# Flamingo block on one core: projections in three fp16 products, x1 in three buffers, reordered small work

## The chip, the cores and the metric

The kernel runs on one core of one Trainium2 chip. The metric is the device time of one execution in microseconds (us); lower is better. The timed runs before the change gave a median of 1494.22 us over 3 runs (1488.73 to 1495.89).

## The reference, cut to what matters

There are 32 batches of 256 tokens with 256 channels. The first part is gated cross-attention with 16 heads of 16 channels; the second is a top-2 mixture of 8 experts with a fixed capacity of 1280 tokens for each expert.

```python
q = _split_heads(query @ Wq + bq, B, S)        # query = layernorm(x)
k = _split_heads(key @ Wk + bk, B, S)          # key = value = ctx
v = _split_heads(value @ Wv + bv, B, S)
score = jnp.einsum('bhqd,bhkd->bhqk', q, k) / np.sqrt(HEAD_DIM)
weights = jax.nn.softmax(score, axis=-1)
attn = jnp.einsum('bhqk,bhkd->bhqd', weights, v)
...
x = x + jnp.tanh(g_xattn[0]) * (out @ Wo + bo)
x = x + jnp.tanh(g_ffn[0]) * experts(layernorm(x))   # router: top 2 of 8, silu(g) * u, down
```

All inputs and outputs are float32. The four projections that the change touches are `query @ Wq`, `key @ Wk`, `value @ Wv` and `out @ Wo`. For each batch each of them is 256x256 times 256x256.

## The kernel before, in words

The program is written out by hand. Every engine has its own instruction list, and semaphores tie the lists together. The attention part (`attention`) is a software pipeline over batches: step i of 37 works on several batches at once. A step makes q and k of batch i, row maxima and v of batch i-1, probabilities and the product with v of batch i-2, the reciprocals of the row sums of batch i-3, the output projection and x1 of batch i-4, the second layernorm's result and the router logits of batch i-5, and it prepares z, the normed x, of batch i+1 and its q projection. Each step has 8 ticks, t = 0 to 7, one for each pair of heads, and the same order of ticks holds on TensorE (PE), ScalarE (ACT) and VectorE (DVE).

In each tick PE runs `key_scores(t)` into `ps_k` (L547) and `scores(t)` into `ps_s` (L532). ACT takes `ps_k` through exp into `pT` (L718), DVE takes row maxima of `ps_s` (L879). The next tick's two products wait for these two readers, as each of the two PSUM tensors has one buffer. Around them stand, by tick:

- t=0: PE transposes maxima and runs `p_v(3)`; ACT adds the bias to q (L699), ahead of the exp, and writes z2 (`zr`, L681) after it; DVE casts q to its high half `qh` (L886).
- t=1: PE projects K (L590); DVE takes the moments of x (L855).
- t=2: PE runs `p_v(0)` and transposes z2; ACT issues the two DMAs of the row sums (`rsum`, L733) and then adds the bias to k; DVE casts `kh`.
- t=3: PE projects V (L605), once k has been read out of `ps_p`, which all four projections share.
- t=4: DVE writes `va`, v plus its bias (L899).
- t=5: PE computes router logits and projects O (L628).
- t=6: PE runs `p_v(2)` and transposes z; ACT copies the transpose to `zT` (L708); DVE computes `x1` (L912) and then the reciprocals `rec` (L920).
- t=7: PE projects Q (L643) for batch i+1. It first waits for `zT` and for `x1`, which reads O out of `ps_p`.

Operands of the four projections are float32 tiles, and each projection is 4 calls of `matmul` that the trace records as 8 instructions. Scores use fp16 already: q and k are split into a high and a low half, and SP's DMAs stack them to the partitions of `qa` and `ka` (L310, 12 DMAs a step). `x1` is one buffer. Its writer at L912 waits until the output DMA of the batch before has read it (`x1_out`), and that DMA is issued by SP in the same step.

SP issues nearly every DMA, strictly in order: x of batch i+2, 4 stacks of `qh`, 2 of `ql`, the context tile `cT` of batch i+1, the row sums `den`, 4 moves inside `u`, 4 stacks of `kh`, the output rows of x1, the rows of z2, 2 stacks of `kl`, `xr` (x again), the reciprocals `rinv` to memory, a wait for their arrival, and their broadcast `rb` back. GpSimd (POOL) makes the low halves `ql` and `kl`, `an` (attention output times reciprocals), `xb`, and the small arithmetic of the two layernorms.

The expert part (`experts`) follows, with fp16 high and low halves in three products for each matrix, and isn't touched.

Of the kernel before, what the change touches and what calls it, by code (L numbers as in the profile page):

```python
# [62 lines left out]
ROUTE_STEP = B + 2  # L63
GROUPS = ((0, TC * (ROUTE_STEP - LAG_E)), (TC * (ROUTE_STEP - LAG_E), T))
# [4 lines left out]
def due(n):  # L69

    return not isinstance(n, int) or n > 0
# [47 lines left out]
def attention(nc, dram, wsel, wts, ident, raw):  # L119
# [4 lines left out]
    with ExitStack() as es:  # L124
# [14 lines left out]
        rt_sb = sb("rt_sb", [P, KC, E])  # L139
        bq_raw = sb("bq_raw", [P, KC])  # L140
# [7 lines left out]
        g_tanh = sb("g_tanh", [P, 1])  # L148
        descend = sb("descend", [P, E])
# [14 lines left out]
        zT = sb("zT", [P, KC, S])  # L164
        cT = sb("cT", [P, NBUF, KC, S])
        q32 = sb("q32", [P, KC, S])
# [10 lines left out]
        va = sb("va", [P, NBUF, TC, KC, HM, 2 * HD])  # L177
# [12 lines left out]
        x1 = sb("x1", [P, TC, D])  # L190
# [31 lines left out]
        gate_ready = sem("gate_ready")  # L222
        waited = sem("waited")
# [7 lines left out]
        c_in = [sem(f"c_in{n}") for n in range(NBUF)]  # L231
        st1_done = sem("st1_done")
# [50 lines left out]
        DVE_CONSTS = 3  # L283
# [12 lines left out]
        def _(sp):  # L296
            sp.dma_start(xt[:, 0, :, :], token_rows(x, 0, D)).then_inc(x_in[0], 16)
            for dst, src in ((wq_sb, dram["wq"]), (wk_sb, dram["wk"]), (wv_sb, dram["wv"]), (wo_sb, dram["wo"]),
                             (rt_sb, dram["router"])):
                sp.dma_start(dst[:], src.rearrange("(c p) n -> p c n", p=P)).then_inc(const_in, 16)  # L300
# [11 lines left out]
            def step(i, r, turn):  # L312
# [51 lines left out]
                if active(i, LAG_E):  # L364
# [4 lines left out]
                    sp.dma_start(token_rows(out, b, D), x1[:]).then_inc(x1_out, 16)  # L369
# [3 lines left out]
                if active(i, 0):  # L373
# [3 lines left out]
                    stack(ka[r], 2, kl, k_stack)  # L377
                if active(i, LAG_D - 1):
# [5 lines left out]
                if active(i, LAG_C + 1):  # L384
# [3 lines left out]
                    sp.wait_ge(rec_done, b + 1)  # L388
                    alone(sp)
                    if due(b):  # L390
                        sp.wait_ge(rb_in, 16 * b)
                    alone(sp)
                    sp.dma_start(rinv.rearrange("(p n) -> p n", p=P), rec[:]).then_inc(rec_out, 16)
# [1262 lines left out]
```

## Time and profile before

| what | value |
| --- | --- |
| median of the timed runs | 1494.22 us |
| the profiled execution: its own time | 1488.54 us |
| the profiled execution: span, first to last instruction | 1486.8 us |
| PE busy | 1304.6 us, 88% of the span |
| DVE busy | 917.5 us, 62% |
| ACT busy | 695.3 us, 47% |
| POOL busy | 472.0 us, 32% |
| DMA bytes, mean rate | 131.76 MB, 89 GB/s |

Attention takes some 660 us from the span's start; routing and the threshold search lie between about 660 and 800 us; the experts run from there to the end. A matmul's record reaches from its start to its modelled end, so records of matmuls overlap, and busy PE is not PE at its peak. The clock column is the granted TensorE clock as a share of full speed.

### The profile page before, as it was taken

How to read it: one execution, taken by the hardware profiler on the slowest of the kernel's cores; microseconds unless marked ns; L12 is line 12 of the kernel's file. 1: busy time of each engine (PE TensorE's matmuls, PEld its weight loads, DVE VectorE, ACT ScalarE, POOL GpSimd, SP SyncE). 2: the span in 40 equal slices, each digit the busy share in tenths (PEclk: the TensorE clock that was granted, in tenths of full speed). 3: DMA queues.
4: the chain of work that ended last, by engine and by line, in shares of the span. 5: the costliest groups of instructions: out<-in, count | busy, mean ns of one | idle time of the engine just before them, and what ended most of it. 6: DMA issues, size and time to landing. Idle time of an engine off the chain costs nothing.

```text
span 1486.8 us, 33672 instructions
## 1 busy us (share of the span) xinstructions
PE 1304.6 (88%) x12245; PEld 989.7 (67%) x12245; DVE 917.5 (62%) x1571; ACT 695.3 (47%) x1128; POOL 472.0 (32%) x581
## 2 busy tenths in 40 slices
PE   3899999999999999975124999999999999999995
PEld 2455555666656656533013889898888889898884
DVE  1676676777767767744676757476655757476342
ACT  1476766777767777752201433343333433343231
POOL 4133333333333333312101233333333333233322
PEclk9999999999999999986556999999999999999998
DMA  3244444444444444434300223223331323212211
GB/s 99 74 114 119 124 123 135 135 130 133 133 121 136 136 127 122 113 106 132 96 28 22 80 62 90 66 58 90 61 94 31 87 61 93 62 30 34 41 23 22
DMA packets 157545, 131.76 MB, mean 89 GB/s; under 512 B 33792, under 2 KB 144256, under 8 KB 157440
## 3 DMA queue, kind: packets, MB, share of 16 engines
q1 hardware_dynamic: 140928, 108.20, 25.6%
q0 software_dynamic: 15360, 21.31, 8.8%
q8 instruction: 74, 1.21, 0.3%
q10 hardware_dynamic: 1152, 0.79, 0.2%
q14 instruction: 31, 0.25, 0.1%
HBM read 71.64 MB, written 28.97 MB: 68 GB/s over the span
## 4 chain that ended last, share of the span: by engine, by line
PE 44%; DVE 4%; DMA 1%; issue 1%; POOL 0%; ACT 0%; POOLq 0%; DVEq 0%; PEldq 0%
PE ps_g L1298 14%; PE ps_u L1298 14%; PE ps_y L1312 14%; DVE junk L1418 2%; PE ps_z L1282 1%; DMA out_rows<-y,sidx 1%; PE ps_i L1265 1%; DVE hot L1506 1%; DVE cand L1441 0%; DVE inc L1436 0%; DVE wl L1430 0%; PE ps_i L1232 0%; DMA wflat<-wsel 0%; DMA got<-rows,gidx 0%; DMA wall<-wflat 0%
## 5 line engine op out<-in xcount | busy, mean ns | idle before, releaser
L879 DVE TENSOR_REDUCE mx<-ps_s 128x4 f32<-128x1024 f32 x256 | 311.5, 1217 | 145.5 <-PE ps_s L532 144.8
L718 ACT ACTIVATE pT<-ps_k 128x1024 f32<-128x1024 f32 x256 | 260.6, 1018 | 106.3 <-PE ps_k L547 106.2
L1387 ACT ACTIVATE sg<-ps_g 128x512 f32<-128x512 f32 x160 | 95.5, 597 | 402.3 <-PE ps_u L1298 402.3
L1575 DVE SCALAR_TENSOR_TENSOR hs<-ps_u,sg 128x512 f32<-128x512 f32 x160 | 109.5, 688 | 260.7 <-ACT sg L1387 260.7
L1203 POOL DMA_INDIRECT out_rows<-y,sidx x80 | 135.3, 1692 | 419.7 <-DVE y L1561 205.6
L1298 PE MATMUL ps_g<-zh,wh 128*128 128x256 f16 x640 | 174.9, 273 | 5.1 <-issue 2.1
L1312 PE MATMUL ps_y<-wh,hh 128*128 128x256 f16 x640 | 174.5, 273 | 2.8 <-DVE hl L1552 2.8
L1298 PE MATMUL ps_g<-zh,wl 128*128 128x256 f16 x640 | 175.0, 273 | 0.0
L1298 PE MATMUL ps_g<-zl,wh 128*128 128x256 f16 x640 | 174.9, 273 | 0.0
L1298 PE MATMUL ps_u<-zh,wh 128*128 128x256 f16 x640 | 174.6, 273 | 0.0
L1298 PE MATMUL ps_u<-zl,wh 128*128 128x256 f16 x640 | 174.5, 273 | 0.0
L1298 PE MATMUL ps_u<-zh,wl 128*128 128x256 f16 x640 | 174.5, 273 | 0.0
L1312 PE MATMUL ps_y<-wh,hl 128*128 128x256 f16 x640 | 174.4, 273 | 0.0
L1312 PE MATMUL ps_y<-wl,hh 128*128 128x256 f16 x640 | 174.4, 273 | 0.0
L561 PE MATMUL ps_v<-pT,va 128*32 128x256 f32 x2048 | 139.7, 391 | 1.1 <-ACT pT L718 1.1
L1187 POOL DMA_INDIRECT got<-rows,gidx x80 | 89.6, 1120 | 114.3 <-DVE sidx L1523 75.1
L547 PE MATMUL ps_k<-qa,ka 49*128 49x256 f16 x1024 | 101.8, 278 | 11.7 <-ACT pT L718 10.7
L1552 DVE TENSOR_TENSOR hl<-hs,hh 128x512 f16<-128x512 f32 x160 | 109.4, 684 | 2.3
L485 POOL TENSOR_TENSOR ve<-mv,eps_sb 128x2 f32<-128x2 f32 x32 | 6.2, 194 | 321.1 <-DVE mv L931 321.1
L1376 ACT CAST hh<-hs 128x512 f16<-128x512 f32 x160 | 98.0, 613 | 20.8 <-DVE hs L1575 20.7
L532 PE MATMUL ps_s<-ka,qa 48*128 48x256 f16 x1024 | 98.8, 270 | 8.6 <-DVE mx L879 5.8
L547 PEld LDWEIGHTS ps_k<-qa,ka 49*128 49x128 f16 x1024 | 29.4, 94 | 95.9 <-issue 49.1
(175 smaller groups left out, 2397.5 us busy)
## 6 DMA issues: line engine op xcount, KB each, us to landing
xt<-in_x SPq DMA_DIRECT2D x32, 256.0 KB, 4.4
cT<-in_ctx SPq DMA_DIRECT2D x32, 256.0 KB, 2.8
qa<-qh SPq DMA_DIRECT2D x128, 64.0 KB, 3.0
ka<-kh SPq DMA_DIRECT2D x128, 64.0 KB, 2.5
xr<-in_x SPq DMA_DIRECT2D x32, 256.0 KB, 2.8
rb<-rinv SPq DMA_DIRECT2D x32, 256.0 KB
out_rows<-x SPq DMA_DIRECT2D x32, 256.0 KB, 2.3
rows<-zr SPq DMA_DIRECT2D x32, 256.0 KB, 2.5
```

The lines of the kernel that those rows point to most:

```text
L532: last = nc.tensor.matmul(ps_s[:, a * 512 + c * S:a * 512 + (c + 1) * S], qa[rB][lo:lo + KROWS, t, c * P:(c + 1) * P], ka[rB][lo:lo + KROW ...
L547: last = nc.tensor.matmul(ps_k[:, a * 512 + c * S:a * 512 + (c + 1) * S], ka[rC][lo:lo + KROWS + 1, t, c * P:(c + 1) * P], qa[rC][lo:lo + ...
L561: last = nc.tensor.matmul(ps_v[g // 2][32 * j:32 * j + 32, (g % 2) * S:(g % 2 + 1) * S], va[:, rr, c, g % 2, value_slot(s), :], pT[:, (s / ...
L718: nc.scalar.activation(pT[:, t % NPT, :, :, :].rearrange("p a c q -> p (a c q)"), ps_k[:], ACT.Exp, scale=SM_SCALE / M_SCALE).then_inc(p_d ...
L879: nc.vector.tensor_reduce(mx[:, t // 4, :, :, t % 4].rearrange("p c a -> p a c"), ps_s[:].rearrange("p (a c k) -> p a c k", a=KC, c=TC), A ...
L1203: nc.gpsimd.indirect_dma_start(out=out_rows, out_offset=bass.IndirectOffsetOnAxis(ap=sidx[ep][:, t:t + 1], axis=0), in_=y[par][:, c, :], i ...
L1298: last = nc.tensor.matmul(bank[:, h * CS:(h + 1) * CS], w[:, a:a + P], zz[:, c, :], start=(k == 0), stop=(k == len(terms) - 1))
L1312: last = nc.tensor.matmul(ps_y[par][:, c * D:(c + 1) * D], hx[:, f, c * P:(c + 1) * P], w[:, a:a + D], start=(k == 0), stop=(k == len(term ...
L1376: nc.scalar.copy(hh[par][:, 2 * m:2 * m + 2, :], hs[m % 2][:]).then_inc(hh_done, 1)
L1387: nc.scalar.activation(sg[m % 2][:], ps_g[m % 2][:].rearrange("p (c q) -> p c q", c=2), ACT.Silu, scale=1.0 / (Z_SCALE * W_SCALE)).then_in ...
L1552: nc.vector.tensor_tensor(hl[par][:, 2 * m:2 * m + 2, :], hs[m % 2][:], hh[par][:, 2 * m:2 * m + 2, :], ALU.subtract).then_inc(hl_done, 1)
L1575: nc.vector.scalar_tensor_tensor(out=hs[m % 2][:], in0=ps_u[m % 2][:].rearrange("p (c q) -> p c q", c=2), scalar=H_SCALE / (Z_SCALE * W_SC ...
```

## The change

The weights of the four projections are multiplied by 64 and split once, at the start, into a high fp16 part (ACT) and a low fp16 part (DVE). The activations z, context and `an` are split in each step: z and context are multiplied by 16, `an` comes out 16 times larger since the ones in `va` are set to 1/16. Each float32 projection (4 calls) becomes 12 fp16 matmuls: high by high, high by low, low by high for each pair of blocks. Readers of `ps_p` scale the result back.

New instructions of a step: ACT `ch` (t=1) and `anh` (t=3), and `zTh` in the place of `zT` (t=6); DVE `cl` (t=3) and `zTl` (t=6); POOL `anl` between `kl` and `xb`. `x1` has three buffers, so that its writer waits for the output DMA of three batches before. The reciprocals move from DVE's t=6 to t=5. PE's transposes of z move ahead of `p_v(2)`. SP loads the context two batches ahead instead of one, and `xr` is issued between `rinv` and the wait for it. `va` has its two inner axes swapped, and its writer becomes one scalar_tensor_tensor for each half.

```diff
@@ constants and tiles
+PW_SCALE = 64.0
+PA_SCALE = 16.0
+P_SCALE = PW_SCALE * PA_SCALE
...
-        zT = sb("zT", [P, KC, S])
+        zTh = sb("zTh", [P, KC, S], F16)
+        zTl = sb("zTl", [P, KC, S], F16)
+        ch = [sb(f"ch{n}", [P, KC, S], F16) for n in range(NBUF)]
+        cl = [sb(f"cl{n}", [P, KC, S], F16) for n in range(NBUF)]
-        va = sb("va", [P, NBUF, TC, KC, HM, 2 * HD])
+        va = sb("va", [P, NBUF, KC, TC, HM, 2 * HD])
-        x1 = sb("x1", [P, TC, D])
+        x1 = [sb(f"x1_{n}", [P, TC, D]) for n in range(NBUF)]
@@ sync
-                if active(i, -1):
-                    if due(i - 1):
-                        sp.wait_ge(p_mm, uses(i - 1, P_USES, P_V) + 1)
+                if active(i, -2):
+                    if due(i):
+                        sp.wait_ge(cl_done, i)
                     alone(sp)
-                    sp.dma_start(cT[:, (r + 1) % NBUF, :, :], token_rows(ctx_t, i + 1, S)).then_inc(c_in[(r + 1) % NBUF], 16)
+                    sp.dma_start(cT[:, (r + 2) % NBUF, :, :], token_rows(ctx_t, i + 2, S)).then_inc(c_in[(r + 2) % NBUF], 16)
...
                     sp.dma_start(rinv.rearrange("(p n) -> p n", p=P), rec[:]).then_inc(rec_out, 16)
+                if active(i, LAG_D - 1):
+                    b = i - LAG_D + 1
+                    if due(b):
+                        sp.wait_ge(xb_done, b)
+                    alone(sp)
+                    sp.dma_start(xr[:], token_rows(x, b, D)).then_inc(xr_in, 16)
...
                     sp.wait_ge(rec_out, 16 * (b + 1))
@@ gpsimd, after kl and ahead of xb
+                if active(i, LAG_D):
+                    pool.wait_ge(anh_done, i - LAG_D + 1)
+                    nc.gpsimd.tensor_tensor(anl[:], an[:], anh[:], ALU.subtract).then_inc(anl_done, 1)
@@ tensor: one of the four projections, and the transposes
+            def terms(high, low, act_high, act_low):
+                return ((high, act_high), (high, act_low), (low, act_high))
...
                         for m in range(KC):
                             for c in range(KC):
-                                last = nc.tensor.matmul(ps_p[:, m * S:(m + 1) * S], wk_sb[:, c, m * P:(m + 1) * P],
-                                                        cT[:, r, c, :], start=(c == 0), stop=(c == KC - 1))
+                                for n, (w, v) in enumerate(terms(wkh, wkl, ch[r], cl[r])):
+                                    last = nc.tensor.matmul(ps_p[:, m * S:(m + 1) * S], w[:, c, m * P:(m + 1) * P],
+                                                            v[:, c, :], start=(c == 0 and n == 0),
+                                                            stop=(c == KC - 1 and n == 2))
...
-                    if t == 6 and active(i, LAG_C):
-                        p_v(2, bC, rC)
                     if t == 6 and active(i, -1):
                         pe.wait_ge(z_done, i + 2)
                         free(x_out, X_USES, X_Z)
                         transposes(z).then_inc(x_mm, 1)
+                    if t == 6 and active(i, LAG_C):
+                        p_v(2, bC, rC)
@@ scalar
+            for high, full in ((wqh, wq_sb), (wkh, wk_sb), (wvh, wv_sb), (woh, wo_sb)):
+                nc.scalar.activation(high[:], full[:], ACT.Copy, scale=PW_SCALE).then_inc(split_high, 1)
...
+                    if t == 1 and active(i, -1):
+                        act.wait_ge(c_in[r1], 16 * (turn1 + 1))
+                        if active(i, 0) and due(i - 1):
+                            act.wait_ge(p_mm, uses(i - 1, P_USES, P_V) + 1)
+                        nc.scalar.activation(ch[r1][:], cT[:, r1, :, :], ACT.Copy, scale=PA_SCALE).then_inc(ch_done, 1)
...
+                    if t == 3 and active(i, LAG_D):
+                        act.wait_ge(an_done, i - LAG_D + 1)
+                        if due(i - LAG_D):
+                            act.wait_ge(p_mm, uses(i - 1, P_USES, P_O) + 1)
+                        nc.scalar.copy(anh[:], an[:]).then_inc(anh_done, 1)
...
-                        from_x(zT, X_Z, p_mm, uses(i - 1, P_USES, P_Q) + 1 if active(i, 0) else 0)
+                        act.wait_ge(x_mm, uses(i, X_USES, X_Z) + 1)
+                        if active(i, 0):
+                            act.wait_ge(p_mm, uses(i - 1, P_USES, P_Q) + 1)
+                        nc.scalar.activation(zTh[:], ps_x[:].rearrange("p (c q) -> p c q", c=KC), ACT.Copy,
+                                             scale=PA_SCALE).then_inc(zTh_done, 1)
@@ vector
+            for low, high, full in ((wql, wqh, wq_sb), (wkl, wkh, wk_sb), (wvl, wvh, wv_sb), (wol, woh, wo_sb)):
+                nc.vector.scalar_tensor_tensor(out=low[:], in0=full[:], scalar=PW_SCALE, in1=high[:], op0=ALU.mult,
+                                               op1=ALU.subtract).then_inc(split_low, 1)
...
+                    if t == 3 and active(i, -1):
+                        dve.wait_ge(ch_done, i + 2)
+                        nc.vector.scalar_tensor_tensor(out=cl[r1][:], in0=cT[:, r1, :, :], scalar=PA_SCALE, in1=ch[r1][:],
+                                                       op0=ALU.mult, op1=ALU.subtract).then_inc(cl_done, 1)
...
-                        if due(bD):
-                            dve.wait_ge(x1_out, 16 * bD)
-                            dve.wait_ge(z2_done, bD)
+                        if due(bD - 2):
+                            dve.wait_ge(x1_out, 16 * (bD - 2))
+                            dve.wait_ge(z2_done, bD - 2)
...
-                    if t == 6 and active(i, LAG_C + 1):
+                    if t == 5 and active(i, LAG_C + 1):
                         b = i - LAG_C - 1
                         dve.wait_ge(den_in, 16 * (b + 1))
...
+                    if t == 6 and active(i, -1):
+                        dve.wait_ge(zTh_done, i + 2)
+                        if active(i, 0):
+                            dve.wait_ge(p_mm, uses(i - 1, P_USES, P_Q) + 1)
+                        nc.vector.scalar_tensor_tensor(out=zTl[:], in0=ps_x[:].rearrange("p (c q) -> p c q", c=KC),
+                                                       scalar=PA_SCALE, in1=zTh[:], op0=ALU.mult,
+                                                       op1=ALU.subtract).then_inc(x_out, 1)
```

## Rows read from the trace of the kernel before

**Rows 1.** Busy time by stage: span, PE, PEld, DVE, ACT, POOL, clock, DMA share, GB/s
```profile
300.00:400.00 100.00, 98.23 (x935) 61.58 (x938) 70.15 (x112) 71.40 (x120) 35.87 (x60) 1.00 0.48 132
```

**Rows 2.** Waits between 100 and 580 us: total us, times, longest us
```profile
DVE x L912 <- DMA out_rows<-x: 18.1, 22, 1.9
...
SPq L293 <- DMA rinv<-rec: 37.6, 24, 1.9
SPq L293 <- DMA rsum<-u: 17.9, 21, 1.5
```

**Rows 3.** Timeline: K projections of batches 5, 6, 15 and 31; start, us
```profile
108.00 1.99 PE L590 MATMUL ps_p<-cT,wk_sb 128*128 128x256 f32 x8
...
130.24 1.99 PE L590 MATMUL ps_p<-cT,wk_sb 128*128 128x256 f32 x8
...
309.87 1.99 PE L590 MATMUL ps_p<-cT,wk_sb 128*128 128x256 f32 x8
...
621.97 1.99 PE L590 MATMUL ps_p<-cT,wk_sb 128*128 128x256 f32 x8
```

**Rows 4.** Timeline of PE and its weight loads, one step from 309.87 us
```profile
311.79 0.11 PEld L547 LDWEIGHTS ps_k<-qa,ka 49*128 49x128 f16 x4 [0.33 <-ACT pT L718]
...
314.51 1.99 PE L605 MATMUL ps_p<-wv_sb,cT 128*128 128x256 f32 x8
...
319.76 1.97 PE L628 MATMUL ps_p<-wo_sb,an 128*128 128x256 f32 x8
...
321.66 0.39 PE L547 MATMUL ps_k<-qa,ka 49*128 49x256 f16 x4
...
324.61 1.99 PE L643 MATMUL ps_p<-zT,wq_sb 128*128 128x256 f32 x8 [0.20 <-DVE x L912]
...
328.52 0.11 PEld L547 LDWEIGHTS ps_k<-qa,ka 49*128 49x128 f16 x4 [0.54 <-ACT pT L718]
```

**Rows 5.** Timeline of ACT, its DMA queue and DVE in the same step
```profile
310.39 1.00 ACT L718 ACTIVATE pT<-ps_k 128x1024 f32<-128x1024 f32 x1
...
312.31 1.14 ACTq L733 DMA_DIRECT2D rsum<-u  x2
...
313.62 0.84 ACT L699 ACTIVATE k<-ps_p,bk_sb 128x256 f32<-128x256 f32 x2 [0.37 <-issue]
...
323.78 0.75 DVE L912 SCALAR_TENSOR_TENSOR x<-ps_p,g_tanh,xb 128x512 f32<-128x512 f32 x1 [0.24 <-DMA out_rows<-x]
...
326.72 0.84 ACT L699 ACTIVATE q<-ps_p,bq_sb 128x256 f32<-128x256 f32 x2 [1.31 <-PE ps_p L643]
```

**Rows 6.** Timeline of SP's DMA queue in the same step, and its stacks' landing
```profile
309.95 2.66 SPq L310 DMA_DIRECT2D qa<-qh  x4
...
322.71 1.23 SPq L310 DMA_DIRECT2D ka<-kl  x2
...
327.09 0.68 SPq L396 DMA_DIRECT2D rb<-rinv  x1
...
DMA to landing us min/median/max: 2.4/2.5/2.6
```

**Rows 7.** What the added operations cost elsewhere: chain, groups; mean ns after the busy us
```profile
825.14 5.24 PE ps_y L1312 x48
...
L1430 DVE SCALAR_TENSOR_TENSOR wl<-raw,wh 128x512 f16<-128x512 f32 x12 | 8.2, 683 | 0.0
...
L1364 ACT ACTIVATE zh<-ps_z 128x512 f16<-128x512 f32 x7 | 4.2, 598 | 75.0 <-PE ps_z L1282 75.0
...
L471 POOL TENSOR_TENSOR kl<-k,kh 128x512 f16<-128x512 f32 x32 | 37.0, 1156 | 13.4 <-DVE kh L893 13.3
...
L879 DVE TENSOR_REDUCE mx<-ps_s 128x4 f32<-128x1024 f32 x256 | 311.5, 1217 | 145.5 <-PE ps_s L532 144.8
```

**Rows 8.** Q projection after a 1.8 us pause; duration ns of POOL's power
```profile
124.31 3.44 PE L643 MATMUL ps_p<-zT,wq_sb 128*128 128x256 f32 x8 [1.82 <-DVE x L912]
...
L436 POOL TENSOR_TENSOR rs<-ve,mhalf x32: 683/690/967, 14.7 to 605.0; 128x2 f32<-128x2 f32 x32
```

More of the change, by code:

```diff
@@ L189, in attention @@
         an = sb("an", [P, KC, S])
-        x1 = sb("x1", [P, TC, D])
+        anh = sb("anh", [P, KC, S], F16)
+        anl = sb("anl", [P, KC, S], F16)
+        x1 = [sb(f"x1_{n}", [P, TC, D]) for n in range(NBUF)]
         st2 = sb("st2", [P, TC, 6])
@@ L377, in step @@
                     stack(ka[r], 2, kl, k_stack)
+                if active(i, LAG_C + 1):
+                    b = i - LAG_C - 1
+                    rr, _ = lagged(r, turn, LAG_C + 1)
+                    sp.wait_ge(rec_done, b + 1)
+                    alone(sp)
+                    if due(b):
+                        sp.wait_ge(rb_in, 16 * b)
+                    alone(sp)
+                    sp.dma_start(rinv.rearrange("(p n) -> p n", p=P), rec[:]).then_inc(rec_out, 16)
                 if active(i, LAG_D - 1):
@@ L604, in step @@
                             for kc in range(KC):
[L605 to L606 removed]
+                                for n, (v, w) in enumerate(terms(ch[rB], cl[rB], wvh, wvl)):
+                                    last = nc.tensor.matmul(ps_p[:, c * D:(c + 1) * D], v[:, kc, c * P:(c + 1) * P],
+                                                            w[:, kc, :], start=(kc == 0 and n == 0),
+                                                            stop=(kc == KC - 1 and n == 2))
                         last.then_inc(p_mm, 1)
@@ L627, in step @@
                             for kc in range(KC):
-                                last = nc.tensor.matmul(ps_p[:, c * D:(c + 1) * D], an[:, kc, c * P:(c + 1) * P],
-                                                        wo_sb[:, kc, :], start=(kc == 0), stop=(kc == KC - 1))
+                                for n, (v, w) in enumerate(terms(anh, anl, woh, wol)):
+                                    last = nc.tensor.matmul(ps_p[:, c * D:(c + 1) * D], v[:, kc, c * P:(c + 1) * P],
+                                                            w[:, kc, :], start=(kc == 0 and n == 0),
+                                                            stop=(kc == KC - 1 and n == 2))
                         last.then_inc(p_mm, 1)
-                    if t == 6 and active(i, LAG_C):
-                        p_v(2, bC, rC)
                     if t == 6 and active(i, -1):
@@ L642, in step @@
                             for c in range(KC):
-                                last = nc.tensor.matmul(ps_p[:, m * S:(m + 1) * S], wq_sb[:, c, m * P:(m + 1) * P],
-                                                        zT[:, c, :], start=(c == 0), stop=(c == KC - 1))
+                                for n, (w, v) in enumerate(terms(wqh, wql, zTh, zTl)):
+                                    last = nc.tensor.matmul(ps_p[:, m * S:(m + 1) * S], w[:, c, m * P:(m + 1) * P],
+                                                            v[:, c, :], start=(c == 0 and n == 0),
+                                                            stop=(c == KC - 1 and n == 2))
                         last.then_inc(p_mm, 1)
@@ L680, in normed_again @@
                     for c in range(TC):
-                        last = nc.scalar.activation(zr[rE][:, c, :], x1[:, c, :], ACT.Identity, bias=sh2[:, c:c + 1],
+                        last = nc.scalar.activation(zr[rE][:, c, :], x1[rE][:, c, :], ACT.Identity, bias=sh2[:, c:c + 1],
                                                     scale=rs2[:, c:c + 1])
```

73 lines of the change are left out of this document (44 added, 29 removed).

## The prediction, made before the change was run

> **What bounds the kernel now.** I read the busy time by stage first. In the attention part PE's records cover 98% of a stretch, at full clock, with DVE and ACT near 70% and POOL at 36% [rows 1]. Records overlap, so that doesn't yet say that PE is the bound; the spacing of the steps and the waits say it. K projections start every (621.97 - 108.00) / 26 = 19.77 us on average, and the quick steps, like the one after 309.87, take 19.2 us [rows 3]. The table of waits shows what makes the difference: 22 times in 24 steps DVE's x1 waits for the output DMA of the batch before, up to 1.9 us [rows 2], and PE's Q projection in turn waits for x1 [rows 4]. In the quick step x1's wait is only 0.24 us [rows 5].
>
> Then I followed one quick step in the timeline, with K's start as zero. PE works through its list nearly without a pause from V (4.64) over O (9.89) to Q (14.74) [rows 3, 4]. Three other bounds lie just below: ACT in the first ticks (tick 2 starts when exp of tick 1 is done, and tick 1 of the next step when the exp of tick 0 is done, which stands behind the bias of q) [rows 4, 5]; DVE's order ahead of Q; and SP, whose list from the stacks of `qh` to the broadcast `rb` takes 327.77 - 309.95 = 17.8 us of the 19.2 [rows 6].
>
> The expert part is not touched, and I leave it as it is.
>
> **The change part by part.** A float32 projection holds PE for 321.66 - 319.76 = 1.90 us (O to the next key scores) [rows 4]. Fp16 matmuls of the same shape run 48 in 5.24 us, 0.109 each [rows 7], so 12 take 1.31. Each projection gives 0.6 us, four of them 2.4 us a step, if nothing else is late. Below nothing the saving could fall only if fp16 ran slower here than in the experts; above 0.6 it can't be. I take 1.31.
>
> The new work per step: ACT `ch`, `anh` 0.6 each (598 ns for such a copy [rows 7]), `zTh` instead of `zT` nothing; DVE `cl`, `zTl` 0.68 each [rows 7]; POOL `anl` 1.16 [rows 7]. Where does each lie?
>
> K starts at 0 and ends at 1.31 instead of 1.9. But tick 2 waits for the exp of tick 1, which ends at 310.39 + 1.00 = 1.52 [rows 5]; so tick 2 starts at 1.58 instead of 1.92, and K gives 0.34, not 0.6. `ch` now stands between `u` and the exp of tick 2: that exp starts at about 2.42, where it was 2.36, so `ch` costs 0.1. ACT's sequencer issues the two row-sum DMAs ahead of the bias of k (1.14 us, 2.44 to 3.58 [rows 5]); with tick 2 earlier they start at about 2.1, k at 3.42 instead of 3.75, and V at 4.35 instead of 4.64. V ends at 5.66, tick 4 starts at 5.72 instead of 6.57.
>
> In tick 3 DVE's list now is kh, maxima, `cl`: maxima 4.65 to 5.87, `cl` to 6.5, then the maxima of tick 4 to 7.7 (1.22 each [rows 7]), `va` to 8.3. Tick 5 starts on PE at 7.58 and needs the maxima at 7.8, so `cl` is just hidden; the cover is used up, and each 0.1 more would be 0.1 of the step. `anh` (5.6 to 6.2) ends as the exp of tick 4 becomes due at 6.16: nothing. `anl` stands behind `kl` on POOL, from about 6.7 to 7.9, behind it only `xb`, needed at 12.2; O needs `anl` at 9.0. Hidden with 1 us to spare. O runs 9.02 to 10.33 (was 9.89 to 11.8), tick 6 starts at 10.38, 1.4 us ahead of before.
>
> Tick 6: transposes of z come first, so `zTh` is ready at about 12.36, 1 us earlier in the tick than with the old order. DVE takes maxima to 12.3, x1 to 12.95 (three buffers: no wait for a DMA), `zTl` to 13.55. Here DVE is the bound: PE would be free for Q at 13.04. Q starts at 13.6 (was 14.74, and 15.3 in an average step). The reciprocals, moved to tick 5, end at 9.75; `den` is there by then, as its load is issued near 5.3. Moving them takes 0.34 us away from between x1 and `zTl`, at no cost in tick 5, where DVE waited for PE before.
>
> Q ends at 14.95, its bias starts 0.3 after (before: 326.72 - 324.61 = 2.1 after Q's start; now 1.6). From the bias to tick 1 nothing changes: 328.52 - 326.72 = 1.80 [rows 4, 5]. Tick 1 at 17.03, K at 17.57. So engines alone would allow 17.6 us a step.
>
> SP's list is the same number of issues. The stack of `kl` starts 12.8 us after that of `qh` [rows 6], 0.7 of it (17.9 / 24 [rows 2]) waits for the row sums, which now come 0.3 earlier. The second `kl` issue is 0.6 later and lands 2.5 after that [rows 6]: 12.3 + 0.1 + 0.6 + 2.5 = 15.5. The scores of tick 0 need it, and stand 2.1 us ahead of K, so that this loop (qh, stacks, scores, maxima, qh) allows 17.6 in a quick step. In an average step SP is some 0.6 later, giving 18.2. After `kl` SP's wait for reciprocals to reach memory (37.6 / 24 = 1.6 us a step [rows 2]) now covers `xr`, and `rinv` goes ahead without waiting for `rec`; `rb` is issued at about 16, `xt` by 17.5. So SP's own round is 17.5 to 18.2 too. Its ends are 17.5 and, if the waits for row sums and reciprocals stay as they are, 19.2 - 0.4 = 18.8. I take 18.0 us a step.
>
> The sum: 26 steps x (19.77 - 18.0) = 46.0 us. The four steps before them have no x1 wait; K, V and Q give 0.3 each: 4 us. The last two or three steps lose O, V or an x1 wait: 3 us. At the start DVE's four low halves of the weights stand ahead of the moments of x (4 x 0.68 = 2.7), `zTl` adds 0.7, the first Q gives back 0.6: plus 2.8. Bounds of that: 0 (constants of POOL hide it) and 5. The loading of context two ahead, the new `va` order and its writer I cost at nothing: they are covered by DVE's wait for PE in tick 4. Total 46 + 4 + 3 - 2.8 = 50 us: 1488.5 goes to 1438.5 for an execution like the profiled one. That one is 5.7 us below the median of the timed runs. Part of this spread should be the x1 wait itself, which goes, so I add half of it: 1441.
>
> **Rivals.**
>
> Contention between DVE and POOL. `cl` is DVE's first large operation in a step that reads two tiles of SBUF, and POOL's `kl` and `anl` run beside it. POOL's power took 690 ns as a rule and up to 967 in a step where the cast of `kh` ran over it [rows 8], so the two do slow each other. If `cl` is held until a POOL operation of 1.16 us [rows 7] ends, it costs up to that, since its cover is used up. At 0.7 on average the step is 18.7, and the time 26 x 0.7 = 18 us more than forecast, 1460. Against it: most of `kl` is over when `cl` becomes due. The Trainium skill (page "SBUF — State Buffer", section "Who interferes with whom") says that a VectorE instruction with two SBUF inputs contends with a GpSimd instruction that reads SBUF, and that whoever comes second is blocked for the other's whole length. The trace's 967 ns is a lengthening by 0.28, less than the cast's own 0.43 us.
>
> Fp16 gives nothing. ACT's and DVE's new work, or a slower pitch of matmuls after switches of data type, eat the 2.4 us, and only the x1 wait goes. The step is 19.1: 26 x 0.67 = 17 us, some 2 at the ends, 2.8 back: 1475 with the addition above. For it speaks that K's and V's starts hang on ACT; against it, O and Q don't.
>
> The clock. After a pause of 1.82 us PE fell to the lower of its two levels, 1.2 GHz, and Q took 3.44 us instead of 1.99 [rows 8]. That step took 130.24 - 108.00 = 22.2 us, the average one 19.8 [rows 3], so one such fall costs some 2.4. With shorter projections PE pauses more: 0.3 ahead of tick 2, 0.2 ahead of V, 0.6 ahead of Q, 0.5 ahead of tick 1. If one of these pauses brings the clock down in every step, the step is 18.0 + 2.4 = 20.4, the time 26 x 0.6 = 16 us more than before, plus 2.8 at the start: 1488.5 + 19 + 3 = 1510. It decides from pauses near those 1.8 us on; mine are a third of it, and quick steps have 0.5 now at full clock [rows 1, 4].
>
> **How the numbers follow.** Forecast 0.62, contention 0.12, fp16 gives nothing 0.16, the clock 0.06, and 0.04 for something that leaves the time where it is. The forecast's own range is 1424 (17.5 us a step) to 1458. The whole range goes to 1421 and 1474. About 0.5%, 7.5 us, can be told from no change here. All cases but the last two are faster by more than that: 0.90; within: 0.04; slower: 0.06.
>
> **What would show it.** K starts about 18 us apart with less scatter than now; each projection's 12 records span about 1.5 us and the next key scores come 1.3 to 1.4 after its start, save K's; no wait of x1 for an output DMA; Q waits for `zTl`; the start is 3 us later. I am wrong if x1 or Q still wait for a DMA, if scores of tick 0 wait long for the stack of `kl`, if DVE's `cl` takes over 0.8 us, or if the clock column shows less than 1.00 in the middle of the attention.

## The result, and the profile after

The median is 1447.26 us (1444.15 to 1447.42), against 1494.90 us (1488.73 to 1495.89) for the kernel before, timed beside it. The ratio is 0.9685, with a 95% interval of 0.9655 to 0.9714: 47.6 us less. The forecast was 1441 us. The profiled execution took 1447.42 us (span 1445.7).

The busy time of the stretch of [rows 1], in the same columns (span, PE, PEld, DVE, ACT, POOL, clock, DMA share, GB/s):

```profile
300.00:400.00 100.00, 95.70 (x1097) 57.61 (x1094) 83.69 (x134) 82.13 (x138) 46.62 (x68) 1.00 0.50 142
```

PE is a little less busy, the three other engines have 11 to 14 points more. The clock stays at the full level. The waits between 100 and 540 us (total us, times, longest us) answer [rows 2]. First the two that matter among PE's:

```profile
PE ps_p L688 <- DVE zTl L998: 12.1, 24, 0.5
PE ps_s L568 <- DMA ka<-kl: 7.0, 6, 2.6
```

and those of SP's queue:

```profile
SPq L317 <- DMA rinv<-rec: 15.8, 24, 2.4
SPq L317 <- DVE qh L954: 13.2, 21, 1.0
SPq L317 <- DMA rsum<-u: 5.9, 6, 2.5
```

DVE's x1 waits for no DMA any more. SP waits for `qh`, the first operand of a step that DVE makes for it, in 21 of 24 steps: its list has a little room. It had some before too: 9.2 us in 18 of 24 steps. A quick step on PE, from 295.45 to 313.20, in place of the one in [rows 3, 4]:

```profile
295.45 0.28 PE L627 MATMUL ps_p<-ch,wkh 128*128 128x256 f16 x1
...
296.97 0.39 PE L583 MATMUL ps_k<-qa,ka 49*128 49x256 f16 x4
...
299.66 0.28 PE L644 MATMUL ps_p<-wvh,ch 128*128 128x256 f16 x1
...
304.39 0.27 PE L669 MATMUL ps_p<-woh,anh 128*128 128x256 f16 x1
...
305.79 0.39 PE L583 MATMUL ps_k<-qa,ka 49*128 49x256 f16 x4
...
309.06 0.28 PE L688 MATMUL ps_p<-zTh,wqh 128*128 128x256 f16 x1 [0.52 <-DVE zTl L998]
...
310.47 0.39 PE L583 MATMUL ps_k<-qa,ka 49*128 49x256 f16 x4
311.02 0.39 PE L568 MATMUL ps_s<-ka,qa 48*128 48x256 f16 x4 [0.16 <-issue]
...
313.20 0.28 PE L627 MATMUL ps_p<-ch,wkh 128*128 128x256 f16 x1
```

A projection takes 305.79 - 304.39 = 1.40 us to the next key scores (it was 1.90), Q starts 13.61 us into the step, and the step takes 17.75 us (it was 19.2).

Where the 41.1 us between the two profiled spans lie (K5 is the K projection of batch 5; `wflat` is the DMA at which the attention's and the routing's results go to the experts):

| stretch | before | after | difference |
| --- | --- | --- | --- |
| start to the first K | 23.51 | 26.68 | +3.2 |
| first K to K5 | 84.49 | 82.12 | -2.4 |
| K5 to K31, 26 steps | 513.97 (19.77 a step) | 472.85 (18.19) | -41.1 |
| K31 to the `wflat` DMA | 97.08 | 92.66 | -4.4 |
| from there to the end | 767.75 | 771.39 | +3.6 |

The last stretch has not one changed instruction. It takes between 767.1 and 771.4 us in the 14 traces of this case, and 768.6 in a second profiled execution of the changed kernel (run `a0_after` below). So its +3.6 lies within the scatter from one execution to the next. That second execution took 1441.13 us, 6.3 less than this one, and yet its 26 steps are as long (473.4 us): what differs lies ahead of them and behind them.

In both kernels the 26 steps are of two kinds. From K5 to K12 (before: to 251.72 us) a step takes 20.53 us before and 18.92 after; from K12 to K31 it is 19.49 and 17.92. The gain is the same in both, 1.6 us. In the early part SP's issues last longer. After, the worst two steps take 21.01 and 21.17 us. The second, from 183.46 to 204.63, on SP's queue:

```profile
183.62 3.33 SPq L335 DMA_DIRECT2D qa<-qh  x4
...
192.21 3.97 SPq L335 DMA_DIRECT2D ka<-kh  x4
197.73 1.23 SPq L335 DMA_DIRECT2D ka<-kl  x2
```

and on PE:

```profile
198.38 0.39 PE L583 MATMUL ps_k<-qa,ka 49*128 49x256 f16 x4
200.94 0.61 PE L568 MATMUL ps_s<-ka,qa 48*128 48x256 f16 x4 [2.16 <-DMA ka<-kl]
...
201.99 1.94 PE L597 MATMUL ps_v<-pT,va 128*32 128x256 f32 x16
...
204.63 0.28 PE L627 MATMUL ps_p<-ch,wkh 128*128 128x256 f16 x1
```

The four stacks of `qh` take 3.33 us to issue, where a quick step has 2.52, and those of `kh` 3.97 instead of 2.62. The third key stack (the two issues of `kl`, the key's low half) goes out at K + 14.27 instead of 12.35, and the scores of tick 0 wait 2.16 us for it. After that pause PE runs at its lower level, 1.2 GHz (granted clock 0.53 from 200.94 to 204.60): `p_v` takes 1.94 us where the same 16 matmuls take 1.07 in the quick step. From the wait's end to K it is 3.69 us, in the quick step 313.20 - 311.02 = 2.18: the fall costs 1.5 us on top of the pause.

The length of the pause doesn't decide this alone. One step earlier the same scores wait longer, and the clock stays:

```profile
181.27 0.39 PE L568 MATMUL ps_s<-ka,qa 48*128 48x256 f16 x4 [2.56 <-DMA ka<-kl]
```

K follows at 183.46, 2.19 us later, and the granted clock in between is 1.00.

### The profile page after: what moved, and what is told of

Read it like the earlier page. It is cut to its first block, busy times and chain, and to the rows that moved or that the text cites. A ratio compares the mean times of both kernels' runs of the same rounds, so it can differ in the third digit from the quotient of the medians.

```text
span 1445.7 us, 34961 instructions
## 1 busy us (share of the span) xinstructions
PE 1256.1 (87%) x12757; PEld 942.2 (65%) x12757; DVE 958.6 (66%) x1640; ACT 731.0 (51%) x1196; POOL 515.6 (36%) x613
## 4 chain that ended last, share of the span: by engine, by line
PE 46%; DVE 4%; issue 1%; DMA 1%; ACT 0%; POOL 0%; DVEq 0%; POOLq 0%; PEldq 0%
PE ps_g L1378 15%; PE ps_y L1392 15%; PE ps_u L1378 15%; DVE junk L1498 2%; PE ps_z L1362 1%; PE ps_i L1345 1%; DVE hot L1586 1%; DVE cand L1521 0%; DVE inc L1516 0%; DVE wl L1510 0%; DMA out_rows<-y,sidx 0%; PE ps_i L1312 0%; DMA got<-rows,gidx 0%; DMA wall<-wflat 0%; DMA wflat<-wsel 0%
## 5 line engine op out<-in xcount | busy, mean ns | idle before, releaser
L597 PEld LDWEIGHTS ps_v<-pT,va 128*32 128x32 f32 x2048 | 54.3, 111 | 52.2 <-issue 25.6
```

The lines of the kernel that those rows point to most:

```text
L597: last = nc.tensor.matmul(ps_v[g // 2][32 * j:32 * j + 32, (g % 2) * S:(g % 2 + 1) * S], va[:, rr, g % 2, c, value_slot(s), :], pT[:, (s / ...
```

## The experiments

My theory after the result: the parts of the change work together. Four bounds lie within one or two us of each other: PE's work, the x1 wait with the clock, the chain x1, `zTl`, Q, and SP's round through its list. The rival: one part brings nearly all, and the miss of 6 us is one hidden cost. "Same" below means that the intervals of the ratios overlap. The changed kernel itself was run again beside three of them:

> The changed kernel unaltered, beside the next three on one chip, so that they can be compared with it: 0.9685 of the kernel before, within 0.003.

It came to 1445.47 us, ratio 0.9672 [0.9642, 0.9702], with a mean step of 18.21 and again one step of 20.81 us among the early ones.

**The parts alone and left out.** Only the three buffers of x1, in the kernel before:

```diff
-        x1 = sb("x1", [P, TC, D])
+        x1 = [sb(f"x1_{n}", [P, TC, D]) for n in range(NBUF)]
...
-                        if due(bD):
-                            dve.wait_ge(x1_out, 16 * bD)
-                            dve.wait_ge(z2_done, bD)
+                        if due(bD - 2):
+                            dve.wait_ge(x1_out, 16 * (bD - 2))
+                            dve.wait_ge(z2_done, bD - 2)
```

> The kernel before with x1 in three buffers and nothing else changed. Theory A (the buffers take the DMA wait and its pauses out, and the fp16 products give their part on top): step 19.1 instead of 19.8, 17 us faster than before, ratio 0.988. Rival B (the buffers are the whole gain, as the change without them was no faster than before): ratio 0.970. Rival C (they do nothing alone): 1.000.

1484.98 us, ratio 0.9943 [0.9923, 0.9962]: half of the expected gain. x1 waits for no DMA, Q starts 14.6 to 15.0 us into each of the 26 steps and the clock is 1.00, but the mean step is 19.53 instead of 19.1. SP is late instead:

```profile
SPq L293 <- DMA rinv<-rec: 44.0, 23, 2.0
SPq L293 <- DMA rsum<-u: 23.6, 17, 2.1
```

Those are 67.6 us in 23 steps, 2.9 a step in which SP stands still in front of a DMA (before: 55.5 in 24, 2.3). It no longer waits for `qh` anywhere: its stacks of `qh` go out 0.3 to 1.5 us into the step, where the kernel before had 0.3 at most.

The opposite, the whole change with one x1 buffer:

```diff
-        x1 = [sb(f"x1_{n}", [P, TC, D]) for n in range(NBUF)]
+        x1 = [sb("x1_0", [P, TC, D])] * NBUF
...
-                        if due(bD - 2):
-                            dve.wait_ge(x1_out, 16 * (bD - 2))
-                            dve.wait_ge(z2_done, bD - 2)
+                        if due(bD):
+                            dve.wait_ge(x1_out, 16 * bD)
+                            dve.wait_ge(z2_done, bD)
```

> The changed kernel with x1 in one buffer again, all else as changed. Theory A (the wait of x1 for its output DMA was worth as much as the fp16 products, and is worse to have now): the output DMA is issued at K + 11.2 and lands 2.3 later, 13.5, while x1 is due at 12.1; x1, zTl and Q each move back by 1.3 us a step, 26 x 1.3 = 34 us on 1447: 1481. Rival B (SP now issues the output rows early enough, the fp16 products carry the gain): under 5 us, 1450.

1498.03 us, ratio 1.0039 [1.0020, 1.0058]: slower than the kernel before, with all of the fp16 work in it. Both theories had it faster. The mean step is 20.13 us. The waits between 100 and 540 us:

```profile
PE ps_p L688 <- DVE zTl L998: 43.7, 22, 2.9
DVE x L985 <- DMA out_rows<-x: 30.6, 21, 2.4
```

and PE's Q projection in the step whose K starts at 370.6:

```profile
385.39 0.28 PE L688 MATMUL ps_p<-zTh,wqh 128*128 128x256 f16 x1 [1.79 <-DVE zTl L998]
385.51 0.27 PE L688 MATMUL ps_p<-zTl,wqh 128*128 128x256 f16 x1
385.62 0.33 PE L688 MATMUL ps_p<-zTh,wql 128*128 128x256 f16 x1
385.74 0.42 PE L688 MATMUL ps_p<-zTh,wqh 128*128 128x256 f16 x1
385.95 0.42 PE L688 MATMUL ps_p<-zTl,wqh 128*128 128x256 f16 x1
...
387.80 0.61 PE L583 MATMUL ps_k<-qa,ka 49*128 49x256 f16 x4
```

Here the reader sees the clock fall in the middle of a projection. The first matmuls start 0.11 us apart, from the fourth on they start 0.21 apart, and Q lasts 387.80 - 385.39 = 2.4 us instead of 1.4. Because PE is ready earlier with fp16, its pause before Q is longer, 1.8 us and more, and falls follow such pauses in many steps, though not in all: after 1.82 us ahead of Q at 326.45, and after 2.92 at 144.79, Q ran at the full level. The granted clock of 300 to 400 us is 0.95 against 1.00. Between K12 and K31, the 6 steps whose Q ran at the full level took 18.7 to 19.6 us, the 13 in which it slowed 20.2 to 22.9. The 6 have a mean of 19.1. So the wait alone costs some 1.2 us a step against the changed kernel's 17.9, near the 1.3 of theory A, and the clock brings the rest. This is the rival "the clock" of the prediction. The two kernels differ in x1's buffers alone, so that it is these which keep it away.

Then the whole change with its orders undone: the reciprocals back in tick 6, the transposes of z behind `p_v(2)`, `xr` behind the wait for `rinv` (the edit moves these three blocks back to where the kernel before has them).

```diff
-                    if t == 5 and active(i, LAG_C + 1):
+                    if t == 6 and active(i, LAG_C + 1):
                         b = i - LAG_C - 1
                         dve.wait_ge(den_in, 16 * (b + 1))
```

> The changed kernel with the three reorderings undone: reciprocals back behind x1 in tick 6, transposes of z back behind p_v(2), the xr load back ahead of rinv. Theory A (zTl sets Q's start; transposes 1.0 us later, reciprocals 0.34 between x1 and zTl): Q 0.4 to 1 us later in each step, 10 to 26 us slower than the changed kernel, ratio 0.976 to 0.986, perhaps with falls of the clock. Rival B (SP sets the average step, so that DVE and PE have room): under 5 us, 0.970.

1481.93 us, ratio 0.9918 [0.9888, 0.9948], worse than both theories. The mean step is 19.26. Its waits:

```profile
SPq L317 <- DMA rinv<-rec: 45.6, 23, 2.2
...
PE ps_p L688 <- DVE zTl L998: 21.3, 23, 0.9
PE ps_s L568 <- DMA ka<-kl: 12.3, 17, 2.2
```

SP waits 45.6 / 23 = 2.0 us a step for `rinv` instead of 15.8 / 24 = 0.7, and `rb` goes out some 18 us into the step instead of 15.6, so that the next step's stacks start late. Against the kernel with x1's buffers alone (0.9943) the fp16 operands bring nothing that can be told. So fp16 pays only with the new order, and x1's buffers bring 0.6% alone and 3.5% (1.0039 to 0.9685) with the rest. That is the first theory, that the parts work together. Which of the three orders counts most was not separated, nor what the earlier load of the context and the new `va` bring.

One rival was not run: the new orders and three buffers on float32 projections. The trace with x1's buffers alone bounds it. In its step from 305.40 to 324.55, 19.15 us long, PE's records cover 18.88 us, and its one wait is 0.20 us ahead of Q; in the changed kernel's step from 295.45 they cover 17.03 of 17.75. While PE has that float32 work, orders could take off some 0.3 us of such a step, by an estimate from these rows, and what the slower ones have above it. The 17.75 us need the fp16 products.

**The disputed contention.** `cl` moved from tick 3, beside POOL's `kl` and `anl`, to tick 5, behind the reciprocals:

```diff
-                    if t == 3 and active(i, -1):
+                    if t == 5 and active(i, -1):
                         dve.wait_ge(ch_done, i + 2)
                         nc.vector.scalar_tensor_tensor(out=cl[r1][:], in0=cT[:, r1, :, :], scalar=PA_SCALE, in1=ch[r1][:],
```

> The changed kernel with DVE's low half of the context moved from tick 3, where it overlaps POOL's kl and anl, to tick 5 behind the reciprocals, where POOL is idle and DVE waits for PE. Theory A (cl is lengthened from 0.68 to 0.73 as a rule, to 0.98 in a quarter of the steps and up to 1.5, and what it exceeds is paid): 0.05 to 0.3 us a step, 2 to 6 us faster than the changed kernel, cl and anl at their short times. Rival B (hidden anyway): no change.

1444.45 us, ratio 0.9657 [0.9627, 0.9686], beside 0.9672 for the changed kernel on the same chip: no difference that can be told, as theory B had it. The contention is there all the same. `cl` in tick 3 (ns min/median/max):

```profile
L964 DVE SCALAR_TENSOR_TENSOR cl<-cT,ch x32: 659/735/1495, 17.2 to 568.9; 128x512 f16<-128x512 f32 x32
```

and in tick 5:

```profile
L992 DVE SCALAR_TENSOR_TENSOR cl<-cT,ch x32: 624/627/683, 17.2 to 573.4; 128x512 f16<-128x512 f32 x32
```

So POOL costs `cl` 0.11 us as a rule and up to 0.87. The timeline shows what sets the amount. The worst step of this trace and a usual one:

```profile
246.69 1.16 POOL L500 TENSOR_TENSOR kl<-k,kh 128x512 f16<-128x512 f32 x1
246.91 1.50 DVE L964 SCALAR_TENSOR_TENSOR cl<-cT,ch 128x512 f16<-128x512 f32 x1
247.80 1.61 POOL L503 TENSOR_TENSOR anl<-an,anh 128x512 f16<-128x512 f32 x1
...
282.39 1.15 POOL L500 TENSOR_TENSOR kl<-k,kh 128x512 f16<-128x512 f32 x1 [0.48 <-DVE kh L961]
283.36 0.73 DVE L964 SCALAR_TENSOR_TENSOR cl<-cT,ch 128x512 f16<-128x512 f32 x1
```

`cl` is issued while `kl` runs, and it ends 248.41 - 247.85 = 0.56 us after `kl`'s end in the first, 284.09 - 283.54 = 0.55 in the second, however much of `kl` was left. It is so in all 46 such steps of the two traces of the changed kernel (100 to 545 us): 0.54 to 0.56 us. Likewise `anl`, issued while `cl` runs, ends 1.00 to 1.04 us after it in all 46. In the one step of each trace in which `cl` came first, it took 0.67 and 0.68 us, and `kl` waited (1.62 and 1.61). So the second of the two stands still until the first has ended, and as a rule `cl` loses little since only 0.2 us of `kl` are left when it is due. In the worst step O starts at 9.61 instead of 8.95, and the step takes 18.23 us, 0.5 more than a quick one; in most steps the loss is hidden.

**SP's list and the third key stack.** In a quick step the scores of tick 0 stand 0.55 us behind the key scores ahead of them (311.02 and 310.47), where other ticks have 0.23: they wait for the third key stack. Two edits bear on this. One issues the third key stack right behind the first two:

```diff
                 if active(i, 0):

                     sp.wait_ge(kh_done, i + 1)
                     alone(sp)
                     stack(ka[r], 0, kh, k_stack)
                     stack(ka[r], 1, kh, k_stack)
+                    sp.wait_ge(kl_done, i + 1)
+                    alone(sp)
+                    stack(ka[r], 2, kl, k_stack)
```

(the copies inside `u`, which stood ahead of `kh`'s stacks, then follow it, and the output rows and z2's rows after them).

> The changed kernel with SP's list reordered: the two stacks of kl are issued right behind those of kh, and the four moves inside u, the output rows and the z2 rows behind them. The stack of kl lands some 3.5 us earlier. Theory A (in the quick step of 17.75 us scores of tick 0 wait 0.3 us for this stack, more in late steps): 0.2 us in quick steps, up to 3 in the two steps of 21 us: 5 to 12 us faster than 1447, 1435 to 1442. Rival B (DVE's zTl alone sets the step): no change, 1447.

1445.32 us, 0.9680 [0.9653, 0.9706]: no gain; the first theory fell. PE waits for no `kl` stack any more, and yet the mean step is 18.42. SP's waits:

```profile
SPq L317 <- DMA rinv<-rec: 23.4, 24, 2.7
SPq L317 <- DMA rsum<-u: 20.1, 18, 2.5
SPq L317 <- DVE qh L956: 0.8, 2, 0.5
```

In place of 13.2 us for `qh`, SP waits for `rsum` (20.1 instead of 5.9) and more for `rinv` (23.4 instead of 15.8). It hardly waits for `qh` any more, twice in 24 steps, which suggests that its own round is now what the step waits for.

The other puts x1 ahead of the maxima of tick 6 on DVE:

```diff
                 for t in range(PAIRS_B):
+                    if t == 6 and active(i, LAG_D):
+                        dve.wait_ge(p_mm, uses(i, P_USES, P_O) + 1)
...
+                        nc.vector.scalar_tensor_tensor(out=x1[rD][:], in0=ps_p[:].rearrange("p (c n) -> p c n", c=TC),
...
                     if active(i, LAG_B):
```

> The changed kernel with DVE's x1 put ahead of the row maxima of tick 6, where DVE idles 1.3 us. Q can start some 0.35 us earlier. Theory A (stack of kl and Q bound the step together): little, 0 to 4 us faster, 1443 to 1447, with a longer wait of tick 0's scores. Rival B (DVE's x1 and zTl ahead of Q alone set the step): 26 x 0.35 = 9 us faster, 1438.

1440.95 us, 0.9652 [0.9627, 0.9678]: the best of all kernels run, but not to be told from the changed kernel (0.9685 and 0.9672). Q starts 13.24 us into a quick step, 0.37 earlier, and PE's wait moves to the third key stack, as theory A had it (7.0 us in 6 steps before):

```profile
PE ps_s L568 <- DMA ka<-kl: 15.5, 20, 3.0
```

No wait for `zTl` is left; quick steps take 17.55 us, 0.2 less, and the mean stays at 18.19. Both edits together:

> Both edits of the two kernels before together. Theory A (two bounds side by side): more than their sum, a step of 17.2 us, 26 x 0.9 = 20 us faster than 1447 if the late steps go too, 1427 to 1433. Rival B (only one of the two counts): as the better of the two alone, 1438.

1445.09 us, 0.9681 [0.9655, 0.9707], mean step 18.44, outside both theories. The edits don't add up either: with the waits for `zTl` and the stack gone, PE waits for the exp (12.1 us, 21 times) and for the maxima (8.2 us, 14 times). SP waits for `qh` only once here, 0.3 us, so that its stacks of `qh` come late again; that the two waits hang on them is likely, not shown.

So I took work from SP. ACT, which waits for PE in tick 7, issues the load of `xr` there, and the store of z2's rows in tick 3:

```diff
-                    sp.wait_ge(z2_done, b + 1)
-                    alone(sp)
-                    sp.dma_start(token_rows(rows, b, D), zr[rr][:]).then_inc(rows_out, 16)
...
-                    sp.dma_start(xr[:], token_rows(x, b, D)).then_inc(xr_in, 16)
...
+                    if t == 7 and active(i, LAG_D - 1):
+                        if due(i - LAG_D + 1):
+                            act.wait_ge(xb_done, i - LAG_D + 1)
+                        nc.scalar.dma_start(xr[:], token_rows(x, i - LAG_D + 1, D)).then_inc(xr_in, 16)
+                    if t == 3 and active(i, LAG_E):
+                        act.wait_ge(z2_done, bE + 1)
+                        nc.scalar.dma_start(token_rows(rows, bE, D), zr[rE][:]).then_inc(rows_out, 16)
```

The writer of z2 now also waits for the rows of the batch before to be stored (`rows_out`), not of three before; the trace shows no such wait of ACT.

> The changed kernel, with two DMAs of each step taken from SP's list and issued by ACT: the load of xr behind the exponential of tick 7, the store of z2's rows behind that of tick 3. SP's list gets two issues of about 0.6 us shorter, and the two waits in front of them go. Theory A: the order of SP's list sets the mean step (18.2 us, where the engines' own chain allows 17.6); then the mean step comes to 17.6 to 17.8 and the time to 1431 to 1437 us. Theory B: the spread above 17.75 us comes from the transfers themselves and from the Q chain (transposes, zTh, zTl, Q), which this leaves alone; then the time stays within 3 us of the changed kernel's 1445 to 1447.

> The same relief of SP, and x1 formed ahead of the maxima of tick 6, as in the earlier run of that alone (1440.95 us, where the Q projection began 0.4 us earlier and the score matmuls then waited for the third key stack). Theory A: SP's list was what took that gain away; with both out of the way the step goes to 17.2 to 17.4 us and the time to 1421 to 1429. Theory B: SP's list is not the limit, and the time stays at 1438 to 1444.

1455.99 us (1454.57 to 1457.58), 0.9762 [0.9738, 0.9787], and 1457.73 (1444.85 to 1463.35), 0.9764 [0.9727, 0.9801]: 9 to 12 us slower than the changed kernel, outside both theories. The second scatters so much that its interval alone leaves open whether it gains 2% on the kernel before. The traces show two things that got worse, and not what each costs. The first are landing times. Issues between 300 and 540 us, KB each and median us to landing, in the changed kernel:

```profile
den<-rsum SPq DMA_DIRECT2D x14, 16.0 KB, 2.3
rinv<-rec SPq DMA_DIRECT2D x13, 16.0 KB, 1.7
```

and with two of the large DMAs on ACT's queue:

```profile
den<-rsum SPq DMA_DIRECT2D x13, 16.0 KB, 3.0
rinv<-rec SPq DMA_DIRECT2D x13, 16.0 KB, 2.6
```

The small transfers that SP waits for land 0.7 to 0.9 us later. SP's queue in a quick step of the first of the two:

```profile
314.52 0.37 SPq L409 DMA_DIRECT2D rinv<-rec  x1
317.37 0.67 SPq L416 DMA_DIRECT2D rb<-rinv  x1
```

In the changed kernel the issues of `rinv` and `rb` are 311.05 - 309.30 = 1.75 us apart, with `xr` between; here 2.85, with nothing. So taking `xr` off SP's list relieves nothing: it was issued while SP waited for `rinv` anyway. The third key stack does go out 0.6 us earlier (K + 11.75), but SP ends its round later. Why a transfer lands later once a second queue carries large ones was not tested; that `xr`, issued 0.15 us ahead of `rinv`, is still moving then is a guess.

The second is on ACT. In the later part two steps of three take 18.1 to 18.3 us (17.58, 18.10, 18.30 in turn), and in those no score waits for the third key stack. PE waits for the exp of tick 1, which stands on ACT behind the write of z2, and that waits for the layernorm's `sh` from POOL. In the step whose K is at 264.87:

```profile
264.81 0.60 ACT L720 ACTIVATE zr<-x,sh,rs 128x256 f32<-128x256 f32 x1 [0.30 <-POOL sh L514]
...
266.86 0.39 PE L574 MATMUL ps_k<-qa,ka 49*128 49x256 f16 x4 [0.50 <-ACT pT L757]
```

ACT waits so 11 times between 100 and 540 us (3.6 us in total), in the changed kernel twice (0.5). With the stack out of the way, another loop of about the same length seems to bound the step.

**One product less.** Two kernels leave out the product of low weights and high activations, the one in the K projection, the other in Q: 0.44 us less for PE in each step.

```diff
-                                for n, (w, v) in enumerate(terms(wkh, wkl, ch[r], cl[r])):
+                                for n, (w, v) in enumerate(terms(wkh, wkl, ch[r], cl[r])[:2]):
```

> The changed kernel without the third product (low weights by high activations) in the K projection: 8 instead of 12 matmuls, 0.44 us less of TensorE's work in each step; this part of the result is left out. Theory A: the end of K is hidden, because the next key scores wait for the exponential of tick 1; only the k bias, and with it kh, kl and their stacks, come earlier, which gives 0 to 4 us in all. Theory B: TensorE's work bounds the step, and all of it is saved, 32 times 0.44 = 14 us: about 1432.

> The changed kernel without the third product in the Q projection: 0.44 us less there in each step; this part of the result is left out. Theory A: the mean step is set by SP's list and the third key stack, so that a shorter Q gives 0 to 4 us. Theory B: the chain x1, zTl, Q, K on VectorE and TensorE sets each step, and Q's 0.44 us is on it: 26 to 32 times 0.44 = 11 to 14 us, about 1433.

K: 1441.56 us, 0.9670 [0.9646, 0.9694]; Q: 1445.46 us, 0.9689 [0.9665, 0.9712]. Neither can be told from the changed kernel, as theory A had it both times. In the second one sees where the time goes:

```profile
525.86 0.28 PE L688 MATMUL ps_p<-zTh,wqh 128*128 128x256 f16 x1 [0.52 <-DVE zTl L998]
...
526.84 0.39 PE L583 MATMUL ps_k<-qa,ka 49*128 49x256 f16 x4
527.80 0.40 PE L568 MATMUL ps_s<-ka,qa 48*128 48x256 f16 x4 [0.57 <-DMA ka<-kl]
...
529.99 0.28 PE L627 MATMUL ps_p<-ch,wkh 128*128 128x256 f16 x1
```

Q is done after 0.98 us instead of 1.41, the scores of tick 0 wait 0.57 us for the third key stack, and from there to K it is 2.19 us, as before the cut (2.18). The step takes 17.74. In a quick step, then, the third key stack sets K, and PE's work has room.

## Why the prediction was right, and where it missed

The measured 1447.26 us lies 6 us above the forecast of 1441 and inside the forecast's own range. Between the two profiled executions the change saves 41.1 us where the sum of the stretches had 50. The medians show less of the miss, since the profiled execution before was a quick one (1488.54 against 1494.90) and the one after was not.

- **The price of a projection** was right: 1.40 us to the next key scores, forecast 1.3 to 1.4.
- **The schedule of the quick step** was right within 0.2 us: V at 4.21 (forecast 4.35), O at 8.94 (9.02), tick 6's key scores at 10.34 (10.38), Q at 13.61 (13.6), the next K at 17.75 (17.57 by the engines, 17.6 by the loop of the third key stack). x1 waits for no DMA, Q waits for `zTl` 24 times, 0.5 us each. But DVE's order ahead of Q is not what ends last there: with Q 0.37 us earlier a quick step lost only 0.2 us, and the third key stack took over, the bound that the prediction had put at 17.6.
- **The mean step** was too small: 18.19 instead of 18.0, 26 x 0.19 = 4.9 us. The quick steps and the late part (17.92) lie near the forecast. What I had not read from the trace is that the early steps have another mean than the late ones: 20.53 against 19.49 already before. I took the average step from waits over the whole attention. Two early steps (21.01 and 21.17) hold all of it: their scores of tick 0 wait 2.56 and 2.16 us for the third key stack, one of the signs of being wrong that the prediction names. A step saves 1.58 us, not 1.77.
- **SP's share** was named (a round of 17.5 to 18.8 us), but taken as one bound among several. The runs show it as one that takes back what other parts give: x1's buffers alone bring 0.6%, fp16 on top of them without the new orders nothing that can be told.
- **The untouched part** was taken as fixed. In the profiled execution it is 3.6 us longer than before, the next largest piece of the miss in this execution; as said above, that is within the scatter.
- **The ends**: start +3.2 (forecast +2.8), first steps -2.4 (-4), last steps -4.4 (-3). They cancel.
- **Contention** was rightly held to be small, though `cl` broke the bound that I gave it: median 0.735 us, but 0.98 and more in 7 of 24 steps (100 to 545 us). The mechanism of the rival was right, its size not: `cl` does wait until `kl` has ended, but as a rule only 0.2 us of `kl` are left then, where the rival took 0.7 us on average. The Trainium skill (page "SBUF — State Buffer", section "Who interferes with whom") says that the ports which VectorE and GpSimd share are an exclusive lock: whoever issues first has them for the whole instruction, and the other blocks. The trace agrees: `cl` ends 0.54 to 0.56 us after `kl` however early it was issued.
- **The clock** was a rival with 0.06. It stayed away here but for the late third key stack of single steps. The run with one x1 buffer shows how near it was: without that part the time is 1498 us, by the wait and the clock together. The 2.4 us that the prediction gives a fall hold the pause too, and its rule that pauses near 1.8 us decide was read from one step. Two steps later in the same trace the pause is longer and nothing falls:

```profile
166.85 1.97 PE L643 MATMUL ps_p<-zT,wq_sb 128*128 128x256 f32 x8 [1.95 <-DVE x L912]
```

That step took 20.80 us against 22.24 for the one with the fall, and Q 1.97 us against 3.44, so that the fall itself cost some 1.5. In the changed kernels it cost 1.0 in the middle of Q and 1.5 after the stack's pause.
- **The addition for the spread** (2.9 us for x1's wait) is not borne out. The spread after is 3.3 us in four runs, 7.2 before, but 6.6 in the five runs of `a0_after` and 10.5 in the twelve with x1's buffers alone, where x1 waits for no DMA either. That the forecast came within 6 us of the median owes something to luck here.
- **The range** doesn't follow from its ends: 18.8 us a step gives 1441 + 26 x 0.8 = 1462, not 1458, and 17.5 gives 1428. The whole range, up to 1474, leaves out the times of two rivals, 1475 and 1510, that hold 0.22 of the chance. The result lies inside by either reckoning.

## What to carry to other kernels

Where several loops through engines and a DMA queue are within 10% of each other, price each part of a change by what it does to the longest loop left, not by the work it removes: here x1's buffers alone were worth 0.6%, the change without its new orders 0.8%, and the change without x1's buffers was 0.4% slower than nothing at all. A queue that issues in order is such a loop, and it shows in what the queue waits for at the head of its list: while it still waits for the step's first operand it has room. In the four kernels above where that wait all but vanished (x1's buffers alone, the old orders, and the two with the third key stack early) its stacks of `qh` went out late, and the step was longer than in the kernel it is compared with or gained less than expected. Read the mean of a step by parts of the run, not only its quick instance, before you multiply.

## What the hardware showed that I had not expected

- The clock fell after pauses of 1.79 us (ahead of Q, with one x1 buffer) and 2.16 us (ahead of the scores of tick 0), and not after the 0.5 us that Q waits in every step. But it stayed at the full level after pauses of 1.82, 1.95, 2.56 and 2.92 us in this case's traces. In the first case the fall came some 0.3 us after the pause's end, inside a projection.
- Of DVE's `cl` and POOL's `kl` or `anl`, the one issued second stands still until the first has ended, whichever engine is first. What it costs hangs on when the second is issued, so that an average length hides it.
- SP's issues are not of one length: four stacks of `kh` take 2.62 us in a quick step and up to 3.97 between 160 and 205 us; before the change `out_rows` took 0.91 us on average from 90 to 240 us and 0.42 from 300 on. What lengthens them is open.
- Two large DMAs moved to another engine's queue made transfers of 16 KB on the first queue land 0.7 and 0.9 us later, with the total traffic nearly unchanged (142 and 141 GB/s between 300 and 540 us).
